# Token mixing on the data instead of in the weights, in a fused attention and feed-forward layer

**Trace summary.** How to read it: one execution, slowest core, us unless ns; L and a number is a source line. 1 busy time by engine, 2 the same in 40 slices (tenths; PEclk the granted TensorE clock), 3 DMA queues, 4 the chain that set the end, 5 groups by cost and what they waited for, 6 DMA issues and landing times.

```text
span 1987.8 us, 40517 instructions
## 1 busy us (share of the span) xinstructions
PE 1874.8 (94%) x13956; PEld 1269.9 (64%) x13956; DVE 1377.3 (69%) x5046; ACT 1204.8 (61%) x2346; POOL 1083.5 (55%) x974
## 2 busy tenths in 40 slices
PE   3899999999999999999999999999999999999994
PEld 2666666666666666666666666666666666666652
DVE  3567777767677777777777777677767777677760
ACT  2266666666666666666666666666666666666652
POOL 2355665555565555566555556655656655555642
PEclk9899999999999999999999999999999999999986
DMA  6234443334443433444333443333343434344311
GB/s 134 73 77 120 107 107 89 95 96 111 110 105 89 101 99 102 120 99 109 95 101 95 106 121 95 99 99 97 95 120 97 108 93 101 94 112 110 94 47 45
DMA packets 140180, 197.15 MB, mean 99 GB/s; under 512 B 27049, under 2 KB 80425, under 8 KB 139977
## 3 DMA queue, kind: packets, MB, share of 16 engines
q10 hardware_dynamic: 56624, 101.35, 19.9%
q1 hardware_dynamic: 83352, 93.22, 19.2%
HBM read 52.83 MB, written 18.87 MB: 36 GB/s over the span
## 4 chain that ended last, share of the span: by engine, by line
PE 74%; DMA 13%; SPq 4%; ACT 3%; issue 2%; DVE 2%; POOL 1%; ACTq 0%; POOLq 0%
PE unit_ps L367 20%; PE unit_ps L358 16%; PE exp_ps L433 14%; PE av_ps L447 13%; PE max_ps L417 9%; DMA q_stack<-negm_lo 6%; DMA out_x<-y 3%; DMA rscratch<-sums 3%; SPq L322 2%; ACT p_first L512 2%; PE unit_ps L382 1%; SPq L319 1%; PE unit_ps L467 1%; DMA rec<-rscratch 1%; DVE tmp L641 1%
## 5 line engine op out<-in xcount | busy, mean ns | idle before, releaser
L605 DVE CUSTOM_DVE_ANT_0 max_ps<-max_ps,causal 128x128 f32<-128x128 f32 (+3 forms) x2048 | 957.8, 517 | 456.4 <-PE max_ps L417 450.5
L433 PE MATMUL exp_ps<-q_stack,k_stack 64*128 64x256 f32 (+2 forms) x2048 | 538.6, 385 | 45.9 <-DMA q_stack<-negm_lo 18.4
L417 PE MATMUL max_ps<-k_stack,q_stack 62*128 62x256 f32 (+2 forms) x2048 | 498.5, 364 | 8.3 <-DMA k_stack<-parts 5.5
L433 PEld LDWEIGHTS exp_ps<-q_stack,k_stack 64*128 64x128 f32 x2048 | 279.9, 187 | 282.1 <-ACT p_second L512 72.5
L512 ACT ACTIVATE p_second<-exp_ps 128x384 f32<-128x384 f32 x512 | 235.3, 485 | 188.0 <-PE exp_ps L433 180.2
L417 PEld LDWEIGHTS max_ps<-k_stack,q_stack 62*128 62x128 f32 x2048 | 283.3, 188 | 95.7 <-DVE mx L605 49.6
L512 ACT ACTIVATE p_first<-exp_ps 128x512 f32<-128x512 f32 x512 | 289.8, 598 | 70.5 <-PE exp_ps L433 66.3
L605 DVE DVE_READ_ACCUMULATOR2_ANT mx<- 128x1 f32 x2048 | 291.0, 142 | 0.0
L710 POOL TENSOR_SCALAR_AFFINE_SELECT p_first<-p_first 128x512 f32<-128x512 f32 x128 | 81.6, 638 | 282.7 <-ACT p_first L512 282.7
L512 ACT ACTIVATE p_third<-exp_ps 128x512 f32<-128x512 f32 x256 | 148.5, 595 | 105.4 <-PE exp_ps L433 105.4
L512 ACT ACTIVATE p_last<-exp_ps 128x256 f32<-128x256 f32 x256 | 95.0, 385 | 117.3 <-PE exp_ps L433 117.3
(11 more groups left out here) (136 smaller groups left out, 4344.7 us busy)
## 6 DMA issues: line engine op xcount, KB each, us to landing
q_stack<-parts ACTq DMA_DIRECT2D x192, 256.0 KB, 3.3
k_stack<-parts ACTq DMA_DIRECT2D x192, 256.0 KB, 3.3
x_in<-in_x SPq DMA_DIRECT2D x32, 512.0 KB, 4.3
y<-in_x SPq DMA_DIRECT2D x32, 512.0 KB, 3.9
num<-av_sb SPq DMA_DIRECT2D x256, 64.0 KB, 2.6
rec<-rscratch SPq DMA_DIRECT2D x32, 512.0 KB, 4.5
out_x<-y SPq DMA_DIRECT2D x32, 512.0 KB, 3.2
q_stack<-negm_hi SPq DMA_DIRECT2D x128, 8.0 KB
```

The lines of the kernel that those rows point to most:

```text
L417: last = nc.tensor.matmul(max_ps[:, t % MAX_BANKS, 2 * P * a:2 * P * a + keys], q_stack[par][rows, slot, P * qt:P * qt + P], k_stack[par][ ...
L433: last = nc.tensor.matmul(exp_view(u)[:, h, :], k_stack[par][rows, slot, P * kt:P * kt + P], q_stack[par][rows, slot, q0:S], start=True, s ...
L605: last = nc.vector.tensor_tensor_reduce(out=max_ps[:, t % MAX_BANKS, col:col + keys], in0=max_ps[:, t % MAX_BANKS, col:col + keys], in1=ca ...
```

**Old kernel.**

- median of three runs: 1978.67 us (1978.17 to 1988.51)
- profiled execution, its span: 1989.59 us, 1987.8 us
- TensorE busy: 1874.8 us (94%)
- VectorE busy: 1377.3 us (69%)
- ScalarE busy: 1204.8 us (61%)
- GpSimd busy: 1083.5 us (55%)
- mean granted clock of TensorE: 0.978

**Reference program.**

```
xn = layernorm(x)
Q, K, V = xn @ Wq.T + bq, xn @ Wk.T + bk, xn @ Wv.T + bv      # then rotation of Q and K
attn = softmax(causal(rope(Q) @ rope(K).T / 4)) @ V           # per head
xr = mu_r * xn + (1 - mu_r) * previous_token(xn)              # zero ahead of the first token
xk = mu_k * xn + (1 - mu_k) * previous_token(xn)
ffn = sigmoid(xr @ W_r) * (square(relu(xk @ W_k)) @ W_v)
out = x + (attn @ Wo.T + bo) + ffn
```

**Change tried.** R and K lose the products with the earlier token. Instead ScalarE, reading each transposed bank, writes 1 - mu times the input shifted by one token into `mix_k` and `mix_r`; VectorE adds mu times the input; ScalarE and GpSimd split the two mixed inputs, one after the other, into one buffer `mb_hi`, `mb_lo`. The squared key stands in `mix_k` instead of `x_in`, so the next input may be loaded once the transposes are done. The normalisation moves from GpSimd to VectorE and writes over the reciprocals `rec`; its split uses `xa_hi`, `xa_lo`. The first input is loaded ahead of the weights, which are split after the first transposes. All order tables have new values.

```diff
-    "load_x": 497, "stats0": 501, "stats1": 506, "stats2": 527, "stats3": 561, "aggr": 568, "rstd": 337, "center0": 600,
+    "load_x": 22, "stats0": 125, "stats1": 229, "stats2": 258, "stats3": 272, "aggr": 322, "rstd": 631, "center0": 593,
...
+            sp.dma_start(x_in[:, :, :], x_tiles[0]).then_inc(x_loaded, 16)
             for n, (name, w) in enumerate((("q", wq), ("k", wk), ("v", wv), ("o", wo), ("r", wr), ("f", wf), ("c", wc))):
...
-                if name in ("K0", "K1"):
-                    return features(bank_of(name), (xa_hi, xa_lo), (("f_now", 1), ("f_old", 0)), P * int(name[1]), k)
-                hi_lo, parts = {"V": ((xa_hi, xa_lo), (("v", 1),)), "R": ((xa_hi, xa_lo), (("r_now", 1), ("r_old", 0))),
-                                "F": ((ga_hi, ga_lo), (("c", 0),)), "O": ((oa_hi, oa_lo), (("o", 0),))}[name[0]]
+                if name in ("K0", "K1"):
+                    return features(bank_of(name), (mb_hi, mb_lo), "f", P * int(name[1]), k)
+                hi_lo, w = {"V": ((xa_hi, xa_lo), "v"), "R": ((mb_hi, mb_lo), "r"),
+                            "F": ((ga_hi, ga_lo), "c"), "O": ((xa_hi, xa_lo), "o")}[name[0]]
...
-                            nc.scalar.activation(xa_hi[:, c, 1:S + 1], bank_of(f"T{c}"), ACT.Copy).then_inc(xn_hi, 1)
+                            nc.scalar.activation(xa_hi[:, c, :], bank_of(f"T{c}"), ACT.Copy)
+                            for mix, rest in ((mix_k, rest_k), (mix_r, rest_r)):
+                                nc.scalar.activation(mix[:, c, 1:S], bank_of(f"T{c}")[:, 0:S - 1], ACT.Copy,
+                                                     scale=rest[:, c:c + 1]).then_inc(weighted, 1)
...
+                            if i == 1:
+                                act.wait_ge(full[last_of_k], n + 1)
+                            else:
+                                act.wait_ge(full[last_of_r], past(n))
+                            nc.scalar.activation(mb_hi[:, :, :], mix[:, :, :], ACT.Copy).then_inc(mix_hi, 1)
...
+                                nc.vector.scalar_tensor_tensor(mix[:, c, :], bank_of(f"T{c}"), mu[:, c:c + 1], mix[:, c, :],
+                                                               ALU.mult, ALU.add).then_inc((mixed_k, free[f"T{c}"])[i], 1)
...
+                        nc.vector.tensor_tensor(rec[:, :, :], num[:, :, :], rec[:, :, :], ALU.mult).then_inc(attn_ready, 1)
...
+                            nc.gpsimd.tensor_tensor(mb_lo[:, :, :], mix[:, :, :], mb_hi[:, :, :].bitcast(F32),
+                                                    ALU.subtract).then_inc(mix_lo, 1)
...
-                        nc.gpsimd.tensor_tensor(num[:, :, :], num[:, :, :], rec[:, :, :], ALU.mult).then_inc(attn_ready, 1)
```

More of the change, by code:

```diff
@@ L43 @@
 AT = {
[3 rows of a table removed]
-    "rope_QA": 710, "rope_QB": 712, "rope_KA": 842, "rope_KB": 859, "rope_add_q": 789, "split_q": 807,
-    "split_q_lo": 861, "rope_add_k": 915, "split_k": 1089, "split_k_lo": 1215, "V0": 818, "V0+": 899, "V1": 845,
[4 rows of a table removed]
-    "recip": 2922, "spread": 3259, "spread_read": 3445, "normalize": 3198, "attn_hi": 3298, "attn_lo": 3200, "O0": 3274,
-    "O0+": 3277, "O1": 3284, "O1+": 3304, "read_O0": 3327, "read_O1": 3492, "store": 3662,
[3 rows of a table added]
+    "mix_r_hi": 1317, "mix_r_lo": 1429, "QA": 665, "QA+": 676, "QB": 683, "QB+": 693, "KA": 749, "KA+": 847, "KB": 899,
+    "KB+": 912, "rope_QA": 535, "rope_QB": 594, "rope_KA": 784, "rope_KB": 921, "rope_add_q": 852, "split_q": 793,
+    "split_q_lo": 890, "rope_add_k": 1004, "split_k": 1017, "split_k_lo": 1367, "V0": 747, "V0+": 818, "V1": 863,
[4 rows of a table added]
+    "recip": 2870, "spread": 2927, "spread_read": 3053, "normalize": 3123, "attn_hi": 3162, "attn_lo": 3392, "O0": 3293,
+    "O0+": 3297, "O1": 3302, "O1+": 3305, "read_O0": 3253, "read_O1": 3300, "store": 3650,
 }
 MAX_AT = [
[4 rows of a table removed]
[4 rows of a table added]
 ]
 TURN_AT = [
[4 rows of a table removed]
-]
[L69 to L73, removed]
[4 rows of a table added]
+]
+M_AT = [[1741], [1957], [2214], [2546]]
+HIGH_AT = [[1770], [1891], [2332], [2644]]
+LOW_AT = [[1631], [1949], [2171], [2440]]
+SEND_AT = [[1619, 1695], [1927, 1961], [2083, 2211], [2410, 2609]]
+LOAD_AT = [[805, 827, 846, 853, 862, 891], [1060, 1314, 1318, 1350, 1414, 1440]]
 EXP_PE_AT = [
[4 rows of a table removed]
[4 rows of a table added]
 ]
 EXP_AT = [
[4 rows of a table removed]
-]
-MASK_AT = [[1938, 1972, 2089, 2175], [2231, 2270, 2362, 2375], [2384, 2561, 2594, 2612], [2627, 2733, 2850, 2851]]
-AV_AT = [[2075, 2076, 2141, 2146], [2269, 2338, 2373, 2404], [2465, 2650, 2671, 2687], [2818, 2840, 2912, 2940]]
-COPY_AT = [[2368], [2624], [2788], [3060]]
[4 rows of a table added]
+]
+MASK_AT = [[2018, 2139, 2280, 2335], [2364, 2399, 2463, 2480], [2739, 2868, 2880, 2891], [2899, 2913, 2920, 2937]]
+AV_AT = [[2061, 2078, 2145, 2170], [2190, 2322, 2443, 2454], [2687, 2699, 2704, 2705], [2761, 2842, 2848, 2849]]
+COPY_AT = [[2153], [2518], [2762], [2845]]
 GROUP_TABLES = (MAX_AT, TURN_AT, M_AT, HIGH_AT, LOW_AT, SEND_AT, LOAD_AT, EXP_PE_AT, EXP_AT, MASK_AT, AV_AT, COPY_AT)
@@ L102 @@
 TURN_TILES = [(0, 1), (0, 1), (2,), (2,), (3,), (3,)]
-WEIGHTS = ("q", "k", "v", "o", "r_now", "f_now", "c", "r_old", "f_old")
+APART = (AT["attn_hi"] - AT["read_T0"]) // SPAN
 def batch_at(t, b, s):
@@ L177, in layer_kernel @@
         weights = {}
-        for name in WEIGHTS:
+        for name in ("q", "k", "v", "o", "r", "f", "c"):
             weights[name] = [sb(f"w{name}_{part}", [P, DC, D], F32R) for part in ("hi", "lo")]
@@ L226, in layer_kernel @@
         r_sb = act_sb[:, :].rearrange("p (a d) -> p a d", a=TT)
+        mix_k, mix_r = sb("mix_k", [P, DC, S]), sb("mix_r", [P, DC, S])
+        relu_k = mix_k
         rot, tmp = sb("rot", [P, 2, S]), sb("tmp", [P, 2, S])
@@ L244, in layer_kernel @@
         ln_step, ln_aggr, ln_stats, ln_root, ln_rstd, xn_ready = (sem(n) for n in ("ln_step", "ln_aggr", "ln_stats", "ln_root", "ln_rstd", "xn_ready"))
-        xn_hi, shares = sem("xn_hi"), sem("shares")
+        weighted, cleared = sem("weighted"), sem("cleared")
+        xn_lo = sem("xn_lo")
+        mixed_k, mix_hi, mix_lo = sem("mixed_k"), sem("mix_hi"), sem("mix_lo")
         rope_done, qk_hi, qk_lo = sem("rope_done"), sem("qk_hi"), sem("qk_lo")
-        bv_full, bo_ready = sem("bv_full"), sem("bo_ready")
+        bv_full, bo_ready, mu_in, shares = sem("bv_full"), sem("bo_ready"), sem("mu_in"), sem("shares")
         ksq, ksq_hi, ksq_lo, r_ready = sem("ksq"), sem("ksq_hi"), sem("ksq_lo"), sem("r_ready")
-        last_of_x = latest("QA", "QB", "KA", "KB", "V0", "V1", "K0", "K1", "R0", "R1")
+        last_of_x = latest("QA", "QB", "KA", "KB", "V0", "V1")
+        last_of_r, last_of_k = latest("R0", "R1"), latest("K0", "K1")
         last_of_f, last_of_o = latest("F0", "F1"), latest("O0", "O1")
[L253 to L257, removed]
         def program(eng, batch):
@@ L285, in prepare @@
             def prepare():
-                sp.wait_ge(consts, 8)
+                sp.wait_ge(consts, 6)
+                sp.wait_ge(w_in, 16 * 7)
                 for stack in k_stack + q_stack:
@@ L298, in batch @@
                 for s in STEPS:
-                    if (n := batch_at(AT["load_x"], b, s)) is not None:
-                        sp.wait_ge(ksq_hi, past(n))
-                        sp.wait_ge(ksq_lo, past(n))
+                    if n := batch_at(AT["load_x"], b, s):
+                        sp.wait_ge(full["T0"], past(n))
+                        sp.wait_ge(full["T1"], past(n))
                         sp.dma_start(x_in[:, :, :], x_tiles[n]).then_inc(x_loaded, 16)
-                        if n == 0:
-                            prepare()
                     for g in range(NG):
@@ L319, in batch @@
                                 sp.dma_start(sums[first:first + 32, :], av_sb[at:at + 33:32, :, :]).then_inc(summed, 16)
+                            sp.wait_ge(attn_ready, past(n))
                             for j in range(GH):
@@ L329, in batch @@
                         sp.wait_ge(r_written, 32 * (n + 1))
-                        sp.wait_ge(attn_ready, past(n))
+                        sp.wait_ge(attn_hi, past(n))
+                        sp.wait_ge(attn_lo, past(n))
                         sp.dma_start(rec[:, :, :], rscratch.rearrange("h c e -> (h c) e").unsqueeze(1).to_broadcast([2 * SLOTS, DK // 2, 2 * S])).then_inc(r_read, 16)
@@ L338, in batch @@
                         sp.dma_start(y[parity_at(AT["load_y"], par)][:, :, :], x_tiles[n]).then_inc(y_loaded, 16)
+            prepare()
             program(sp, batch)
@@ L344, in _ @@
         def _(pe):
-            pe.wait_ge(consts, 8)
+            pe.wait_ge(consts, 6)
             def claim(b, name, g=None):
@@ L352, in _, with features, tokens, bias_of_values @@
             TERMS = ((0, 0), (0, 1), (1, 0))
[L354 to L359, removed]
-                return last
[L362 to L368, removed]
-                return last
```

(172 more changed lines are left out.)

19 lines of the change are left out of this document (7 added, 12 removed), and 44 rows, old and new, of tables (AT, EXP_AT, EXP_PE_AT, MAX_AT).

**Predicted.** The prediction took TensorE to bound the kernel: 1979 us, less 181 for removed products, plus 42 for new waits, less 8 at the start, gives 1832 us, range 1796 to 1890.

**Effect.** Faster: a run takes 7.0% less time than it did.

The kernel after takes 1841.72 us (1840.42 to 1846.20) against 1978.42 us, a ratio of 0.9301, 95% interval 0.928 to 0.9322: 137 us less. The forecast was 1832 us, range 1796 to 1890.

The account below looks back on a forecast made before the run.

Parts of the forecast that it names:

- TensorE bounds, so whatever leaves its queue shortens the run, unless the other engines can no longer feed it: Mid-run, TensorE was busy 197.0 of 200 us, VectorE 146.2, so removing TensorE work should save time if the others keep up.
- The 181 us for the products: Old-weight products leaving R and K on TensorE were to save 5.6 us a sequence, 181 us over 32.
- The 42 us for waits on fuller engines: New TensorE waits, with VectorE at nearly nine tenths of its load, were estimated at 1.3 us a sequence, 42 us.
- The 8 us at the start: Loading the input ahead of the weights was to save about 8 us at the start of the run.
- The other side: Unhidden copy and low part ahead of K and R lose 7.2 us a sequence, ending near 2020 us; chance of slower 0.05.

**Why the total came out near and the reasoning did not.**

The main cause of the 137 us: TensorE lost 36 matmuls a sequence, worth 168 us, and the rest of the change, of which SyncE's queue order and the moved normalisation are shown to be needed, kept TensorE fed while it did the shorter work (busy 197.0 of 200 us in the middle of the run, against 186.7 with the products taken out of the old kernel and nothing else changed). Both were needed, by the ratios to the kernel before:

```
                             products in   products out
all else as before              1             1.0075
all else as in the change       1.0135        0.9301
```

- **"TensorE bounds, so whatever leaves its queue shortens the run, unless the other engines can no longer feed it": this step failed.** The prediction judged the condition by busy time, and no other engine was as busy. With nothing but the products taken out the old kernel took 1998.25 us against 1984.47, though TensorE's busy time fell by 77.5 us. At 94% busy TensorE had neighbours of nearly the same length: chains of transfers and short steps, one of them read at 58.1 us in that run against a period of 58.8 us before, from copied sums over gathers, store, the store's landing, the send of the maxima, exponentials, reciprocals and the normalisation on GpSimd back to copied sums. The busy shares that the prediction read cannot show them, since no engine in them but TensorE is full. A part of the missing gain is the clock: with TensorE waiting, its mean granted clock fell to 0.951 from 0.978, some 110 us more at 1.2 GHz, at most about 50 us of time by the distances between starts at either level (0.42 and 0.23 us). The Trainium skill, page "Perfetto Trace Analysis", section "Identifying the Most-Contended Engine", says that the busy share of matmuls is not a good measure of how close to roofline a kernel is. The trace agrees: the share still read 90% in that kernel, which TensorE's work did not bound.
- **The 181 us for the products** were nearly the right size, but only beside the rest of the change: putting them back into the changed kernel cost 168 us, 5.3 us a sequence against 5.6 forecast from the distances between starts.
- **The 42 us for waits on fuller engines: wrong in kind.** The prediction expected TensorE to stand 42 us longer for engines with more to do. Its time not busy did not rise (30.2 us before and 23.3 after, between 260 and 1660 us), although VectorE rose to 84% in the middle (167.66 of 200 us). The mixing on ScalarE, VectorE and GpSimd together cost 12 to 15 us (1829.76 us without it past the first sequence). In place of longer standstills, the starts of TensorE's remaining matmuls moved apart by 1.65 us a sequence, 53 us over 32. The mixing is not the reason, as without it the period is still 54.10 us against 54.27. In the new order 17 stretches of unit matmuls stand among the score matmuls of a sequence against 15; the start behind such a change comes some 0.09 us later (0.21 instead of 0.12 us after a unit matmul of 256 columns, 0.33 instead of 0.24 after one of 512), so two more stretches, which are four more changes, make about 0.4 of the 1.65 us, an estimate. Where the rest comes from is not shown.
- **That the total came near is luck.** A term of 42 us for waits, of which the run without the mixing shows 12 to 15, stood where 53 us of matmuls further apart belonged, and the order of the queues, on which the whole gain hung, was no term at all.
- **The 8 us at the start** held, though no row stood behind them: the first transposes moved from 28.0 to 11.9 us, but by the second sequence's only 7.6 us were left (75.6 to 68.0), because the copy of the first V waits for the setup transfers, and TensorE for it (9.7 us).
- **The other side**, copy and low part of the mixed inputs standing unhidden ahead of K and R, did not come: that would have ended near 2020 us, and TensorE waited 7.3 us for `mb_lo`, the low part, in all.
- **What the sum left out** is what the gain hung on. With SyncE's old queue order in the changed kernel it took 2052.76 us, and with the normalisation alone back on GpSimd 2091.01 us; each loses more than the whole gain. The prediction had priced the order at nothing and the normalisation as busy time. Waits start the loss and the clock adds to it: in these two kernels TensorE's mean granted clock is 0.910 and 0.908 against 0.976. By the distances between starts at either level (0.42 and 0.23 us) that is up to 127 of the 211 us and up to 133 of the 249 us, an estimate.

Open: the second bound of the old kernel was more than one loop (two moved entries in SyncE's queue gave 36 us with the products out, then the path over the normalisation held), and how many there are was not tried. That the old places cost 211 and 249 us holds for this order of the other queues; another order made for them was not tried. The new order of the four other queues, the earlier load of x and the changed buffers were not varied by themselves, so what each gives is not shown.

**What to carry to other kernels.**

Before pricing a removal by the busiest engine, follow the chain of waits through one period in the steady state and ask which steps are neither on that engine nor movable: transfers, landings and in-order queues between them. If that loop is as long as the engine's work, the removal gives nothing by itself. In a kernel whose queues are ordered for one period, a step put on another engine must be priced by what stands behind it in that queue, not by its busy time. Waits of the busiest engine should be looked at together with its granted clock, since here they cost a second time there.

**What the runs showed of the hardware.**

- One wait in a queue that only issues transfers can delay what stands behind it: in the old kernel without the products the load of y was issued 0.02 us after the store had landed (3.32 us), and the send of the maxima behind it, which needs nothing of the store, 0.05 us after that issue was done. The Trainium skill, page "DMA: Bandwidth & Descriptors", section "Anatomy of one DMA — SWDGE (gpsimd) path", says that waits on semaphores are held by the issuing sequencer and not by the DMA engines. These rows, of SyncE's queue, agree.
- TensorE's clock fell behind its waits: with SyncE's old order in the changed kernel TensorE stood 3.81 us for a send, and the 128x512 matmuls behind it started 0.42 us apart (1.2 GHz) against 0.23 us later in the same sequence (2.4 GHz).
- The normalisation of 128x1024 took 2.37 us on GpSimd and 1.24 us on VectorE; in this queue order that move was worth 249 us, of which the difference in duration explains 36 (1.13 us times 32). The rest is what stood behind it in GpSimd's queue (TensorE waited 161.6 us for the masks) and TensorE's lower clock.
